# Gated expert values in PSUM instead of an SBUF buffer, in an attention and mixture-of-experts kernel

### Which function is being tuned?

```python
def _lora_in(xf, W, b, A, B):
    base = jnp.einsum('td,ehd->teh', xf, W)
    low = jnp.einsum('ter,ehr->teh', jnp.einsum('td,erd->ter', xf, A), B)
    return base + low + b
...
scores = jax.nn.softmax(xf @ Wg.T, axis=-1)
expert_weights, expert_indices = jax.lax.top_k(scores, 2)
expert_weights = expert_weights / expert_weights.sum(-1, keepdims=True)
...
h1 = _lora_in(xf, W1, b1, A1, B1)      # 256 -> 512
h3 = _lora_in(xf, W3, b3, A3, B3)      # 256 -> 512
g = jax.nn.silu(h1) * h3
y_e = _lora_out(g, W2, b2, A2, B2)     # 512 -> 256
y = jnp.einsum('te,ted->td', gates, y_e)
...
x = x + gb * y
```

### Which lines change?

The SBUF buffer `g_full` goes. The gating writes its result over the left half of the block's PSUM bank, whose h1 the silu has already read; the rounding to g_hi and the subtraction to g_lo read it there. TensorE no longer waits for the gating of the tile before ahead of each block; it still waits for `x_split`, which VectorE signals after the last g_lo of the tile before.

```diff
-        g_full = sb("g_full", [P, HK, FT])
...
                 pe.wait_ge(x_split, g + 1)
                 for m in range(HK):
-
-                    pe.wait_ge(h_read, 4 * g + (m + 1))
...
                         act.wait_ge(h_read, 4 * g + (m + 4))
-                        nc.scalar.copy(g_hi[:, m - 1, :], g_full[:, m - 1, :]).then_inc(g_hi_done, 1)
+                        nc.scalar.copy(g_hi[:, m - 1, :], h_bank[m - 1][:, 0:FT]).then_inc(g_hi_done, 1)
...
                         dve.wait_ge(silu_ready, 4 * g + (m + 1))
-                        v.scalar_tensor_tensor(out=g_full[:, m, :], in0=h_bank[m][:, FT:2 * FT], scalar=b13[:, 1, e, m:m + 1],
+                        v.scalar_tensor_tensor(out=h_bank[m][:, 0:FT], in0=h_bank[m][:, FT:2 * FT], scalar=b13[:, 1, e, m:m + 1],
                                                in1=silu[:, m, :], op0=ALU.add, op1=ALU.mult).then_inc(h_read, 1)
                     if m:
                         dve.wait_ge(g_hi_done, 4 * g + m)
-                        v.tensor_tensor(g_lo[:, m - 1, :], g_full[:, m - 1, :], g_hi[:, m - 1, :].bitcast(F32), ALU.subtract
+                        v.tensor_tensor(g_lo[:, m - 1, :], h_bank[m - 1][:, 0:FT], g_hi[:, m - 1, :].bitcast(F32), ALU.subtract
                                         ).then_inc(g_split, 1)
```

### What did one profiled run look like?

How to read it: one execution, slowest core, us unless ns; L and a number is a source line. 1 busy time by engine, 2 the same in 40 slices (tenths; PEclk the granted TensorE clock), 3 DMA queues, 4 the chain that set the end, 5 groups by cost and what they waited for, 6 DMA issues and landing times. The chain is left out here.

```text
span 1122.2 us, 22616 instructions
## 1 busy us (share of the span) xinstructions
PE 932.2 (83%) x6666; PEld 737.0 (66%) x6666; DVE 683.9 (61%) x2108; ACT 606.9 (54%) x1413; POOL 409.9 (37%) x407
## 2 busy tenths in 40 slices
PE   6596997998989988989989732289999898998995
PEld 3263665665756756657657522269889797897995
DVE  3685775776776757758777521355666656666553
ACT  2285774775775757757767500144444445454442
POOL 1043313322225124232221402045555656556544
PEclk9798998998998989999999965599999999999998
DMA  7688745946566468467654131776575556744443
GB/s 223 125 184 212 182 110 124 210 96 173 124 131 170 114 125 194 120 168 150 125 171 97 64 83 76 223 223 138 145 182 113 156 126 152 208 76 126 85 87 47
DMA packets 98049, 158.14 MB, mean 141 GB/s; under 512 B 12916, under 2 KB 58741, under 8 KB 97070
## 3 DMA queue, kind: packets, MB, share of 16 engines
q1 hardware_dynamic: 80862, 124.13, 44.9%
q0 software_dynamic: 17104, 33.10, 13.0%
HBM read 104.23 MB, written 65.76 MB: 151 GB/s over the span
## 5 line engine op out<-in xcount | busy, mean ns | idle before, releaser
L637 ACT ACTIVATE probs<-s_bank,neg_max 128x512 f32<-128x512 f32 (+3 forms) x512 | 254.6, 539 | 109.2 <-DVE neg_max L908 108.1
L908 DVE CUSTOM_DVE_ANT_0 s_bank<-s_bank,bias_w 128x512 f32<-128x512 f32 (+3 forms) x512 | 240.7, 510 | 46.6 <-PE s_bank L472 34.6
L493 PE MATMUL t_bank<-ident,probs 128*128 128x128 f32 x1280 | 213.3, 283 | 16.1 <-DVE probs_t L917 8.6
L472 PE MATMUL s_bank<-k_st,q_st 128*128 128x512 f32 (+3 forms) x512 | 175.4, 386 | 50.6 <-DMA k_st<-qk_d 25.0
L493 PEld LDWEIGHTS t_bank<-ident,probs 128*128 128x128 f32 x1280 | 148.5, 145 | 50.4 <-issue 16.0
L1260 PE MATMUL h_bank<-x_hi,w_hi 128*128 128x256 f32 x560 | 163.1, 291 | 1.4 <-issue 1.4
L1324 ACT ACTIVATE silu<-h_bank,b 128x256 f32<-128x256 f32 x140 | 66.2, 473 | 176.4 <-PE h_bank L1260 176.3
L1260 PE MATMUL h_bank<-x_lo,w_hi 128*128 128x256 f32 x560 | 159.6, 285 | 0.0
L1260 PE MATMUL h_bank<-x_hi,w_lo 128*128 128x256 f32 x560 | 159.4, 285 | 0.0
L646 ACT COPY probs_t<-t_bank 128x512 f32<-128x512 f32 (+1 forms) x256 | 123.6, 483 | 64.1 <-PE t_bank L493 64.0
L472 PEld LDWEIGHTS s_bank<-k_st,q_st 128*128 128x128 f32 x512 | 90.3, 197 | 96.8 <-ACT probs L637 52.8
(11 more groups left out here) (185 smaller groups left out, 1560.3 us busy)
## 6 DMA issues: line engine op xcount, KB each, us to landing
q_st<-qk_d SPq DMA_DIRECT2D x128, 128.0 KB, 4.6
k_st<-qk_d SPq DMA_DIRECT2D x128, 128.0 KB, 4.4
rows_d<-pad_d SPq DMA_DIRECT2D x24, 521.0 KB, 5.9
raw<-in_w_all SPq DMA_DIRECT2D x48, 256.0 KB, 3.9
tile_m<-rows_d SPq DMA_DIRECT2D x35, 265.0 KB, 4.0
tile_x<-rows_d SPq DMA_DIRECT2D x36, 256.0 KB, 3.6
qk_d<-part_hi SPq DMA_DIRECT2D x32, 256.0 KB, 5.6
qk_d<-part_lo SPq DMA_DIRECT2D x32, 256.0 KB, 5.8
```

Of the source, the lines that this page charges most:

```text
L472: mm = pe.matmul(s_bank[n % 4][:, col:col + w], q_st[m][:, hl, j * P:(j + 1) * P], k_st[m][:, hl // 2, 0:w], start=True, stop=True)
L493: mm = pe.transpose(t_bank[n % 2][:, col:col + P], probs[h % 4][:, src:src + P], k.ident[:])
L637: nc.scalar.activation(probs[i % 4][:, P_AT[j]:P_AT[j] + w], s_bank[(3 * i + slot) % 4][:, col:col + w], ACT.Exp, bias=neg_max[:, i % 4, j ...
L908: v.tensor_tensor_reduce(s, s, k.bias_w[:, i, T - w:T], -1.0, BIG, ALU.add, ALU.min, neg_max[:, i % 4, j:j + 1]).then_inc(biased, 1)
```

### How long did it take before?

| quantity | value |
|---|---|
| median of 3 runs | 1129.81 us (1124.75 to 1138.96) |
| profiled execution, its own time | 1123.93 us |
| its span in the profile | 1122.2 us |
| busy over the span: PE, DVE, ACT, POOL | 83%, 61%, 54%, 37% |
| busy from 686 to 1110 us: PE, DVE, ACT, POOL | 362.4, 236.4, 181.7, 219.7 us of 424 |
| granted TensorE clock from 760 to 1110 us | 0.96 to 1.00 |

### Did it help?

New time over old: 0.9723, so faster.

The changed kernel took 1101.15 us (median, 1099.80 to 1102.04) against 1130.59 us (1124.75 to 1138.96) for the kernel before in the same comparison: ratio 0.9723, 95% interval 0.9672 to 0.9775. It is faster by 2.8%, about 29 us.

What follows compares the result with a forecast made beforehand. TensorE was taken to bound the expert stage; 27 us of gaps less 4 us left over gave net 23 us, so 1101 to 1107 us from 1129.8 and the profiled 1123.9, say 1105, 8 in 10 between 1095 and 1118.

Steps and rivals of the forecast that it cites:

- Which tiles: Expert stage: TensorE waits for g_lo in the 14 tiles preparing the next expert's weights, 21.8 us before second-layer matmuls.
- The mechanism: VectorE's g_lo, with one input in PSUM, no longer waits behind GpSimd: about 0.42 us, against a 695 ns average.
- the way named to the other side: GpSimd's successive subtractions also hold single-SBUF-input instructions, and PSUM accesses lengthen a tile's chain: 1132 us, no gain.
- The dropped wait: TensorE's wait for the gating was already covered by its wait for x_split: worth nothing.
- What the change adds: Gating writes PSUM instead of SBUF, ScalarE's g_hi reads PSUM, instruction counts stay: little added.
- The size: Whole kernel: net gain of 23 us, from 27 us of gaps less 4 us left over.
- the gap before the second-layer matmuls: In weight-preparing tiles, TensorE's gaps cost about 1.9 us a tile, 14 x 1.9 = 27 us.
- The other term: In weight-preparing tiles ScalarE still makes w_hi ahead of the last g_hi: about 0.3 us a tile, 4 us, left.

### Why was the prediction right?

The main cause: in the kernel before, VectorE's subtraction g_lo = g_full - g_hi, both inputs in SBUF, was held while GpSimd's weight subtractions ran, and TensorE, which bounds the expert stage, waited for it. With one input in PSUM it is no longer held. The forecast was 1105 us, 8 in 10 between 1095 and 1118, and a gain of over 2% at 0.55. The mean g_lo fell from 695 to 417 ns, TensorE's idle time behind it from 21.8 to 1.1 us, the expert stage from 364.3 to 336.4 us, the kernel to 1101.15 us, ratio 0.9723 (0.9672 to 0.9775).

- **Which tiles.** The forecast placed the whole loss in the 14 tiles that also prepare the next expert's weights. Right, but for the first of them, which had no long g_lo: after the change such a tile takes 11.1 to 11.9 us, before mostly 13.2 to 13.5 us, and a plain tile 8.9 to 9.1 us in both. With GpSimd's weight subtractions left out of 12 of these tiles, the kernel before fell to 1098.27 us, ratio 0.9761 (0.9703 to 0.9818), its g_lo to a mean of 447 ns. The changed kernel had nothing left to gain from the same omission: 0.8 us of the expert stage.
- **The mechanism.** The forecast read from one multiplication of 1.29 us on GpSimd, beside which VectorE's gating ran undelayed at 0.48 us, that an instruction with a single SBUF input isn't held. Right: after the change g_lo ran at 0.41 to 0.43 us inside a row of three GpSimd subtractions of 4.36 us. The one reading was thin, but it held: with most weight subtractions left out of the kernel before, beside one such multiplication the gating took 0.49 us and g_lo, with two SBUF inputs, 0.98 us. With only the gated values of block 1, the second of four, back in SBUF, the expert stage lost 21.1 of the 27.9 us again. With only those of block 0, whose g_lo meets no weight subtraction, it lost 0.6 us, and with only those of block 2 3.5 us, where I had expected 16 to 23 us: g_lo was held there for 2.3 to 2.8 us in three tiles and only to 0.8 us in ten. This also rules out the way named to the other side, that a row of several subtractions would hold even a single SBUF input. The Trainium skill, "SBUF — State Buffer", section "Who interferes with whom", states the rule: a VectorE instruction with two SBUF inputs contends with a GpSimd instruction that reads SBUF, one with at most one such input, outside what the page calls 2-port performance modes, does not. The traces here agree, 2.7 to 3.7 us against 0.42 us.
- **The dropped wait** of TensorE was forecast as worth nothing. Right: dropped alone, it gave a ratio of 0.9987 (0.9964 to 1.0009).
- **What the change adds** was forecast as little. Right: the gating went from 483 to 493 ns, 1.4 us over 140, and g_hi from 400 to 375 ns.
- **The size** came out low: 23 us net forecast, 27.9 us measured in the expert stage and 29 us in the median. The median alone doesn't settle it: in the two later comparisons the kernel before took 1124.39 and 1125.64 us, only 23 to 24 us above the changed kernel's 1101.15 us. The expert stage is steadier: it took 364.27 us in the kernel before and 363.63 us with the wait alone dropped. The mis-sized term is the gap before the second-layer matmuls, set at 1.9 us a tile, 27 us. The other term, 4 us left over because ScalarE's w_hi still delays the last g_hi, is about right by TensorE's weight loads, which still wait 4.1 us behind g_lo, and high by its matmuls, which wait 1.1 us. As 27.9 us came back net in the 13 tiles that lie in the measured stretch, 2.1 us each, the gap itself was about 2.2 to 2.5 us, by an estimate that adds these 1.1 or 4.1 us. I had set it between TensorE's two idle times, 21.8 and 30.1 us, which are 1.6 and 2.2 us in each of 14 tiles. The lower one misses part of a gap: in the 13 tiles the time in which TensorE ran no matmul fell by 20.2 us, but the time shown as busy fell too, from 153.1 to 145.3 us, 7.7 us. Part of that is that the first matmul after a gap is itself longer (0.38 against 0.28 us): the group behind g_lo lost 2.9 us of busy time (86.2 to 83.3 us).

### What carries over to other kernels?

When the same instruction shows two very different lengths in one trace, look at what GpSimd was doing in the long ones, and at how many of the instruction's inputs lie in SBUF; moving one input to PSUM, where it is free to lie there, takes the hold away without moving any work. Count the cost of a hold at the engine that waits for its result, and from the distance of whole tiles rather than from idle time, which leaves out, among other things, the slower start behind a gap. A hold also delays what is queued behind it: with one g_lo held for 2.88 us, TensorE waited 0.65 us before the matmuls of that block, and 0.35 us before those of the next, whose own g_lo was short.

### What did the runs show of the hardware?

- A held g_lo wasn't let in between two GpSimd subtractions when the input of the second was ready well before the first ended: with block 1 in SBUF it took 2.88 us beside two of them that lasted 3.13 us together. With block 2 in SBUF, the input of the next subtraction was ready only 0.1 to 0.2 us before the one in front ended in ten tiles, and g_lo took 0.8 us; in three tiles it was ready 0.45 to 0.9 us before, and g_lo took 2.3 to 2.8 us. No run varied this time by itself. The Trainium skill, "SBUF — State Buffer", section "SBUF: two separate sides", says that whichever of the two instructions starts first has the port pair for the whole of it. Here the traces differ: the long holds outlast the one subtraction that was running (1.25 us from start to start), and in one tile of the kernel before the record of g_lo even begins 0.26 us ahead of the first subtraction's:

```profile
826.93 3.68 DVE L1389 TENSOR_TENSOR g_lo<-g_full,g_hi 128x256 fp32r<-128x256 f32 x1
827.19 3.13 POOL L1424 TENSOR_TENSOR w_lo<-raw,w_hi 128x512 fp32r<-128x512 f32 x2
```

- The hold is not peculiar to the weight subtractions: GpSimd's multiplication for y_sb, two inputs in SBUF, held a g_lo with two SBUF inputs to 0.98 us, while the gating ran at 0.49 us beside the same multiplication.
- Holding g_lo didn't measurably slow GpSimd: its 42 weight subtractions took 61.0 us before and 60.6 us after. VectorE's writing of the gated value to PSUM rather than SBUF cost 10 ns an instruction, and ScalarE's reading it there saved 25 ns.
